# Playing the rest of each staggered walk in the order of the data flow

**Trace summary.** The page is one execution under the profiler, slowest core; times in us unless marked ns, Lnnn a source line. Parts: engine busy times, 40 slices in busy tenths (PEclk is TensorE's granted clock), DMA queues, the critical chain, the costliest instruction groups (busy, mean ns, idle before and its releaser), DMA issues. The chain is left out here.

```text
span 5059.4 us, 129078 instructions
## 1 busy us (share of the span) xinstructions
PE 3990.2 (79%) x23072; PEld 2947.8 (58%) x23073; DVE 3561.9 (70%) x12501; ACT 3055.4 (60%) x6864; POOL 3126.2 (62%) x3248
## 2 busy tenths in 40 slices
PE   6967776777699996777779999978886277777777
PEld 2334444776677774444457777767775255555555
DVE  9989886665488885666646666667775267777777
ACT  6925553766577774666656666656675155555555
POOL 0047776777677756655546566457673777777770
PEclk9989998998899998999989999999998589989999
DMA  0023333766566655777768888768886466666664
GB/s 23 0 59 101 105 101 98 219 216 198 156 191 201 202 188 190 244 240 240 236 197 262 253 256 258 242 220 275 273 282 215 113 191 195 195 198 196 199 198 137
DMA packets 613680, 956.78 MB, mean 189 GB/s; under 512 B 100096, under 2 KB 255888, under 8 KB 613584
## 3 DMA queue, kind: packets, MB, share of 16 engines
q1 hardware_dynamic: 494848, 746.65, 43.4%
q0 software_dynamic: 100672, 181.64, 15.0%
q10 hardware_dynamic: 18064, 27.47, 1.5%
HBM read 517.00 MB, written 438.38 MB: 189 GB/s over the span
## 5 line engine op out<-in xcount | busy, mean ns | idle before, releaser
L588 POOL DMA_INDIRECT M<-table_a,six x1176 | 1128.8, 960 | 506.9 <-issue 319.9
L1031 PE MATMUL banks<-M,OH 128*128 x7840 | 1119.1, 296 | 310.4 <-DVE OH L1422 124.1
L1031 PEld LDWEIGHTS banks<-M,OH 128*128 128x128 f32 x7840 | 1009.8, 200 | 354.7 <-issue 344.1
L588 POOL DMA_INDIRECT M<-table_b,six x784 | 800.3, 1021 | 362.1 <-issue 203.7
L681 ACT ACTIVATE AG<-banks x1176 | 633.5, 590 | 474.2 <-PE banks L1031 451.9
L578 POOL DMA_INDIRECT edges_by_block<-pack,pos_i x392 | 376.9, 962 | 416.2 <-DVE pos_i L1307 301.6
L698 ACT ACTIVATE HO<-H,BI,SC 128x128 f32 (+1 forms) x1176 | 483.9, 482 | 115.0 <-DVE BI L1469 98.1
L1422 DVE TENSOR_TENSOR OH<-banks,dstrel 128x1024 f32<-128x1024 f32 x392 | 478.4, 1221 | 59.9 <-PE banks L1031 48.8
L708 ACT ACTIVATE SD<-MV,epsc 128x4 f32<-128x4 f32 x490 | 145.7, 297 | 581.7 <-DVE MV L1491 300.4
L588 POOL DMA_INDIRECT M<-table_pairs,dix x392 | 413.0, 1053 | 119.5 <-issue 100.9
L588 POOL DMA_INDIRECT M<-table_pairs,six x392 | 378.7, 966 | 128.2 <-issue 112.8
(11 more groups left out here) (319 smaller groups left out, 8385.3 us busy)
## 6 DMA issues: line engine op xcount, KB each, us to landing
XZ<-state SPq DMA_DIRECT2D x490, 256.0 KB
table_a<-T SPq DMA_DIRECT2D x294, 256.0 KB
state<-T SPq DMA_DIRECT2D x294, 256.0 KB
state<-H SPq DMA_DIRECT2D x196, 256.0 KB
own_products<-T SPq DMA_DIRECT2D x98, 512.0 KB
table_pairs<-T SPq DMA_DIRECT2D x98, 512.0 KB
M<-messages SPq DMA_DIRECT2D x98, 512.0 KB, 4.4
XZ<-in_x SPq DMA_DIRECT2D x194, 256.0 KB
```

Of the source, the lines that this page charges most:

```text
L588: nc.gpsimd.indirect_dma_start(out=M[:, slot, :], out_offset=None, in_=table, in_offset=bass.IndirectOffsetOnAxis(ap=idx, axis=0)).then_in ...
L1031: last = mm(banks[:, ds(sums_at[k], P)], OH[:, b * US + k, :], source[:, ds(rows_at[k], P)], start=False, stop=False, skip_group_check=True)
```

**Timings so far.**

| what | measured |
|---|---|
| median of 3 runs | 5063.67 us (5058.39 to 5070.7) |
| profiled execution | 5061.24 us, its span 5059.4 us |
| busy: PE / DVE / ACT / POOL | 79% / 70% / 60% / 62% |
| mean granted TensorE clock | 0.937 |
| one window of the last walk on PE (L1031, two runs of eight matmuls) | 5004.81 to 5006.95 us |
| one-hot tiles of a window (DVE L1422), mean of one | 1221 ns |
| copy of four turned blocks (ACT L681, HT), mean of one | 590 ns |
| POOL idle at L597 until the next table is stored | 73.7 us at the longest |

**Computes.**

```python
h = relu(layernorm(x)); x = x + gcn(h)            # two convolutions, one by one
h = relu(layernorm(x)); x = x + (concat(h, mean(h[src] by dst)) @ W.T + b)
h = relu(layernorm(x)); x = x + sage(h)           # two convolutions, hidden 256
h = relu(layernorm(x))
m = gelu([h[src], h[dst], edge_weight] @ We1 + be1) @ We2 + be2
u = gelu([h, segment_sum(m, dst)] @ Wu1 + bu1) @ Wu2 + bu2
x = x + layernorm(h + u, gamma, beta)
```

**Modification.** Each part may carry a third value, its depth: the time at which it works on group g, counted in groups, is g + depth (the lag where none is given). The written-out slots ahead of the loop and the loop stay as they were. What is left past the loop is sorted by g + depth, ties by the order of the parts, and played in that order. Every engine does its own sorting.

```diff
-    most = max(lag for lag, _ in parts)
+    parts = [part if len(part) == 3 else (*part, part[0]) for part in parts]
+    ends = sorted((g + depth, k, g) for k, (lag, _, depth) in enumerate(parts) for g in range(GROUPS - lag, GROUPS))
+    most = max(lag for lag, _, _ in parts)
...
-    for n in range(GROUPS, GROUPS + most):
-        for lag, do in parts:
-            if n - lag < GROUPS:
-                do(*divmod(n - lag, 2))
+    for _, k, g in ends:
+        parts[k][1](*divmod(g, 2))
```

Two of the stages, walk 2's to 3's groups (d = 2) and the fourth walk, by engine (ACT, PE, DVE):

```diff
-            staggered(act, [(4, normed(2, None)), (1, sums(1)), (3, deviations(2, (s_pre, at(2, "pre")))), (4, turned(2)), (5, product(2))])
+            staggered(act, [(4, normed(2, None), 1.2), (1, sums(1), -0.8), (3, deviations(2, (s_pre, at(2, "pre"))), 1.0), (4, turned(2), 1.9), (5, product(2), 2.5)])
...
-            staggered(act, [(6, product(4)), (0, step_tiles), (1, sums(3)), (4, hidden4)])
+            staggered(act, [(6, product(4), 2.2), (0, step_tiles), (1, sums(3), -0.8), (4, hidden4, 1.2)])
...
-            staggered(pe, [(0, walk(3)), (3, hidden4), (4, out4)])
+            staggered(pe, [(0, walk(3)), (3, hidden4, 0.5), (4, out4, 1.5)])
...
-            staggered(dve, [(4, summed_rows), (4, stats), (4, variances), (0, onehots(1)), (4, roots), (4, offsets),
-                            (6, added(2, lambda i, b: [q(Z4(i, b))], sv, "sv"))], chain, 2)
+            staggered(dve, [(4, summed_rows, 0.3), (4, stats, 0.4), (4, variances, 0.5), (0, onehots(1)), (4, roots, 1.1), (4, offsets, 1.15),
+                            (6, added(2, lambda i, b: [q(Z4(i, b))], sv, "sv"), 2.55)], chain, 2)
...
-            staggered(dve, [(0, onehots(3)), (6, added(4, lambda i, b: [q(XB[:, b, :])[:, 2 * h:2 * h + 2, :] for h in range(2)], sv, "sv")), (4, hidden_sums), (2, pre4), (5, based4)], chain, 1)
+            staggered(dve, [(0, onehots(3)), (6, added(4, lambda i, b: [q(XB[:, b, :])[:, 2 * h:2 * h + 2, :] for h in range(2)], sv, "sv"), 2.2), (4, hidden_sums, 0.9), (2, pre4, 0.3), (5, based4, 1.9)], chain, 1)
```

The stage of the last walk (SyncE, ACT, PE, DVE; L is LEADE):

```diff
-            staggered(sp, [(LEADE + 3, load6), (0, store_edges), (5, load_edges), (LEADE + 5, late6), (LEADE + 7, store6)])
+            staggered(sp, [(LEADE + 3, load6, -1), (0, store_edges), (5, load_edges, -5), (LEADE + 5, late6, 0.1), (LEADE + 7, store6, 2.6)])
...
-            staggered(act, [(1, messages), (LEADE + 5, hidden6), (LEADE + 2, copied6), (LEADE, sums(5)), (LEADE + 6, deviations(6, (s_fin, 0))), (LEADE + 3, turned(6))])
+            staggered(act, [(1, messages, -20), (LEADE + 5, hidden6, 1.2), (LEADE + 2, copied6, -1), (LEADE, sums(5), -4), (LEADE + 6, deviations(6, (s_fin, 0)), 1.9), (LEADE + 3, turned(6), 0.2)])
...
-            staggered(pe, [(0, walk(5)), (3, turn_rows(6, T1)), (4, hidden6), (5, out6)])
+            staggered(pe, [(0, walk(5)), (3, turn_rows(6, T1), 0.5), (4, hidden6, 0.7), (5, out6, 1.3)])
...
-            staggered(dve, [(0, edges6), (L + 6, updated), (L - 1, onehots(5)), (L + 7, final)], chain, 4)
+            staggered(dve, [(0, edges6), (L + 6, updated, 1.5), (L - 1, onehots(5), -4.5), (L + 7, final, 2.0)], chain, 4)
```

More of the change, by code:

```diff
@@ L105, in staggered @@
     for n in range(2 * first):
-        for lag, do in parts:
+        for lag, do, _ in parts:
             if n >= lag:
@@ L450, in store1 @@
                 sp.dma_start(states[1][2 * i + b], T2[:, b, :]).then_inc(sv[b], 16)
-            staggered(sp, [(1, load1), (3, store1), (5, placed(1, tabs[1], T1, (s_t1, "t1"), st))])
+            staggered(sp, [(1, load1, 0), (3, store1, 0.5), (5, placed(1, tabs[1], T1, (s_t1, "t1"), st), 2.5)])
             kept(1, "sv", sv)
-            staggered(sp, [(1, loaded(2, states[1], XB, (s_row, "row"), in_)), (5, placed(2, tabs[0], T1, (s_t1, "t1"), st)), (5, whole_rows(2, states[2], T2, (s_t2, "t2"), sv))])
+            staggered(sp, [(1, loaded(2, states[1], XB, (s_row, "row"), in_), -1.2), (5, placed(2, tabs[0], T1, (s_t1, "t1"), st), 2.7), (5, whole_rows(2, states[2], T2, (s_t2, "t2"), sv), 2.8)])
             kept(2, "sv", sv)
@@ L470, in load_own @@
                 sp.dma_start(SX[:, b, :], own_d[g][:, W4:2 * W4]).then_inc(in_[b], 16)
-            staggered(sp, [(3, placed(3, tabs[1], HO, (s_ho, "ho"), st)), (0, loaded(3, states[2], XB, (s_row, "row"), in_)),
-                           (2, whole_rows(3, states[3], H, (s_var, "var"), sv)), (6, store_own)])
+            staggered(sp, [(3, placed(3, tabs[1], HO, (s_ho, "ho"), st), 1.8), (0, loaded(3, states[2], XB, (s_row, "row"), in_)),
+                           (2, whole_rows(3, states[3], H, (s_var, "var"), sv), 0.9), (6, store_own, 5)])
             def placed5(i, b):
@@ L491, in scales4 @@
                 sp.dma_start(ES[:, b, :], rdr_row.rearrange("(g j) p -> g (j p)", j=Q4)[ds(g, 1), :].broadcast_to([P, W4])).then_inc(rl[b], 16)
-            staggered(sp, [(0, scales4), (1, load_own), (3, loaded(4, states[3], XB, (s_t2, "t2"), late)),
-                           (5, placed(4, tabs[0], T1, (s_t1, "t1"), st)), (5, whole_rows(4, states[4], T2, (s_t2, "t2"), sv))])
+            staggered(sp, [(0, scales4), (1, load_own, 0), (3, loaded(4, states[3], XB, (s_t2, "t2"), late), 0.4),
+                           (5, placed(4, tabs[0], T1, (s_t1, "t1"), st), 2.3), (5, whole_rows(4, states[4], T2, (s_t2, "t2"), sv), 2.35)])
             kept(4, "sv", sv)
-            staggered(sp, [(0, loaded(5, states[4], XB, (s_row, "row"), in_)), (1, whole_rows(5, states[5], H, (s_var, "var"), sv)),
-                           (3, placed5)])
+            staggered(sp, [(0, loaded(5, states[4], XB, (s_row, "row"), in_)), (1, whole_rows(5, states[5], H, (s_var, "var"), sv), 0.9),
+                           (3, placed5, 2.7)])
             kept(5, "sv", sv)
@@ L801, in _ @@
             settled(act, 0)
-            staggered(act, [(0, sums(0)), (2, turned(1)), (1, normed(1, Z)), (3, product(1))])
+            staggered(act, [(0, sums(0)), (2, turned(1), 1.7), (1, normed(1, Z), 1.0), (3, product(1), 2.3)])
             settled(act, 1)
-            staggered(act, [(4, normed(2, None)), (1, sums(1)), (3, deviations(2, (s_pre, at(2, "pre")))), (4, turned(2)), (5, product(2))])
+            staggered(act, [(4, normed(2, None), 1.2), (1, sums(1), -0.8), (3, deviations(2, (s_pre, at(2, "pre"))), 1.0), (4, turned(2), 1.9), (5, product(2), 2.5)])
             def own_first(i, b):
@@ L811, in _ @@
             settled(act, 2)
-            staggered(act, [(1, sums(2)), (5, turned(3)), (3, deviations(3, (s_pre, at(3, "pre")))), (7, own_first), (3, normed(3, None))])
+            staggered(act, [(1, sums(2), -0.8), (5, turned(3), 2.4), (3, deviations(3, (s_pre, at(3, "pre"))), 1.0), (7, own_first, 4.6), (3, normed(3, None), 1.2)])
             def hidden4(i, b):
@@ L832, in _ @@
             settled(act, 3)
-            staggered(act, [(6, product(4)), (0, step_tiles), (1, sums(3)), (4, hidden4)])
+            staggered(act, [(6, product(4), 2.2), (0, step_tiles), (1, sums(3), -0.8), (4, hidden4, 1.2)])
             settled(act, 4)
-            staggered(act, [(4, normed(5, None)), (1, sums(4)), (3, deviations(5, (s_pre, at(5, "pre")))), (4, turned(5)), (5, product(5)), (4, turned_stored(5, h5_d))])
+            staggered(act, [(4, normed(5, None), 1.2), (1, sums(4), -0.8), (3, deviations(5, (s_pre, at(5, "pre"))), 1.0), (4, turned(5), 1.9), (5, product(5), 2.5), (4, turned_stored(5, h5_d), 2.6)])
             def messages(i, b):
@@ L1034, in walk @@
                 return do
-            staggered(pe, [(0, walk(0)), (3, products(1, w2[:, :])), (2, turn_rows(1, HO))])
-            staggered(pe, [(0, walk(1)), (4, products(2, wlT[:, :, :].rearrange("p k d -> p (k d)"))), (3, turn_rows(2, HO))])
+            staggered(pe, [(0, walk(0)), (3, products(1, w2[:, :]), 2.0), (2, turn_rows(1, HO), 1.5)])
+            staggered(pe, [(0, walk(1)), (4, products(2, wlT[:, :, :].rearrange("p k d -> p (k d)")), 2.1), (3, turn_rows(2, HO), 1.7)])
             def own3(i, b):
@@ L1046, in own3 @@
                 last.then_inc(s_own, 1)
-            staggered(pe, [(0, walk(2)), (4, turn_rows(3, HO)), (6, own3)])
+            staggered(pe, [(0, walk(2)), (4, turn_rows(3, HO), 1.9), (6, own3, 3.2)])
             def hidden4(i, b):
@@ L1067, in out4 @@
                 last.then_inc(s_mm, 1)
-            staggered(pe, [(0, walk(3)), (3, hidden4), (4, out4)])
-            staggered(pe, [(0, walk(4)), (4, products(5, we1[:, :, :].rearrange("p k d -> p (k d)"))), (3, turn_rows(5, HO))])
+            staggered(pe, [(0, walk(3)), (3, hidden4, 0.5), (4, out4, 1.5)])
+            staggered(pe, [(0, walk(4)), (4, products(5, we1[:, :, :].rearrange("p k d -> p (k d)")), 2.1), (3, turn_rows(5, HO), 1.7)])
             def hidden6(i, b):
@@ L1452, in _ @@
             link(v.tensor_scalar(dstT[:, :], node, 2.0, 1.0, ALU.mult, ALU.add))
-            staggered(dve, [(0, onehots(0)), (2, pre1), (2, biased1)])
+            staggered(dve, [(0, onehots(0)), (2, pre1, 0.5), (2, biased1, 0.2)])
```

(6 more changed lines are left out.)

**Outcome.** Run time went up by 1.2%.

The changed kernel took 5129.28 us (median of 8 runs, 5123.49 to 5140.99) against 5066.49 us for the kernel before: a ratio of 1.0124, interval 1.0111 to 1.0137, so 62.8 us slower. The profiled execution's span is 5125.8 us against 5059.4 us.

What follows compares the result with a forecast made beforehand. The prediction held that the last walk decides: five rings at 37 us, a first wait of about 4 and perhaps 2 lost after window 97 gave +43, shaded for drain gains to 5102 us, range 5066 to 5132.

Steps and rivals of the forecast that it cites:

- The ring through one-hots and sums: Last walk, windows 92 to 97: work that overlapped becomes one chain through TensorE, ScalarE and VectorE; five turns cost 37 us.
- The length of the ring: Last walk: one turn from walk to one-hots sums to 14.2 us, with handovers about 14.6, in place of 7.24.
- The first stalled window: Last walk, window 92: the first wait for one-hots costs about 4 us.
- The earlier drains: Between walks, where the next gathers wait for the last table rows: gains and losses together about zero.
- The drain behind the fourth walk: TensorE idles only 1.69 us before its last product; a scaling now waits for an addition, a few us lost.
- the drains that were to gain a few us: Normalising drains between walks: the addition moves into the gap before the reciprocal, a few us won.
- The drain past window 97: After the last walk: near 7 us a group again, no gain, perhaps 2 us lost.
- a sum of +43: Whole kernel: all terms together cost 43 us, before a little was taken off for drains between the walks.

**Why the direction was right and the size too small.**

**The main cause.** In the last walk, what VectorE and ScalarE have left past their loops still feeds TensorE inside its loop, for windows 92 to 97. The new order on those two engines puts instructions that TensorE needs at once behind instructions that wait for TensorE's latest products. The windows then run one after the other, about 18.7 us apart instead of 7.2, and windows 91 to 97 take 110.4 us instead of 43.4: +67.0 us, where the whole kernel lost 62.8 us. With the last walk alone back in its old order the kernel took 5062.51 us and that stretch 43.4 us. With only three items of the last walk moved (one-hots ahead of the next update, GELU and turned copy ahead of the window's sums, deviations behind both) it took 5056.84 us and 44.5 us, where the kernel before took 5070.46 us on the same chip: with these three put right, the new order is 0.25% faster than the old one.

**The forecast as a whole.** It put the change at 38 us lost, 5102 us; 62.8 us were lost, and 5129.28 us lies 2.7 us inside the upper end of its range. The direction and the place follow from its reasoning. That the time still fell inside owes to the width of the range and not to the sum, of which two terms were too small and one ring was missing.

**The ring through one-hots and sums.** The forecast: a window's one-hots stand behind the update of the group whose output products TensorE has just made, and those products need a GELU and a turned copy that stand behind the sums of the window before. Forecast as the cause, and shown: TensorE waits about 3.5 us for one-hots and 3.8 us for the turned copy in each of the six windows, and moving only the one-hots one place earlier or only the sums one place later brought the stretch to 82.5 or 82.9 us. Both are in-order effects: neither instruction lacks its input, they stand in line. The Trainium skill says in "PSUM — Partial Sum Buffer", section "Engine vs sequencer instructions", that the queues of ScalarE and VectorE are strictly first in, first out; the traces agree, with a GELU held up behind a 7.84 us wait for variances that it does not need (in the kernel with one-hots and sums both moved).

**The length of the ring: this step was too small.** The forecast summed it to 14.6 us at the durations seen in the busy kernel; it measured 18.7 us. The cycles were 18.2 to 19.3 us long. The terms, from the one at 5029.87 us, the longest: the walk with its handover 3.8 us where 2.1 was put, hidden and output products 7.4 where 5.0 was put (5038.21 to 5045.63; 6.7 on the mean of the five cycles), the transposition 0.9 which was left out of the sum, all the rest as summed. The two big terms are nearly all clock: granted 0.72 on the mean over these windows against 1.00 before, with the same eight matmuls at 1.92 and 1.10 us. In every cycle TensorE waits twice, the matmuls behind each wait run at the lower level, 1.2 GHz, and its share of the ring grows. The forecast had taken all its durations from rows at the full clock. So five cycles cost 5 x (18.7 - 7.2) = 57 us where 37 was forecast.

**The first stalled window.** Forecast at 4 us, measured at 9.6 us: window 92 came 16.8 us after window 91 (4956.96 to 4973.78) instead of 7.2. TensorE waited there not for the one-hots alone (3.53 us) but also 4.05 us for a GELU, which stood behind a 3.99 us wait of the deviations, the square roots of the variances. With the deviations alone put later this window came after 12.6 us.

**Only one ring was seen: a step that was missing.** The forecast had the deviations nowhere in its ring. With one-hots and sums both moved the kernel still took 5098.09 us, its windows 13.6 us apart, because GELU and copy stood behind the deviations of the group before. Cutting this second ring alone wins back nothing that the times tell, as moving the deviations alone left 5132.22 us, but with the first ring cut on both engines it kept half of the loss (30.3 us of 62.8). It already set the pace with the one-hots alone put earlier, where ScalarE waited 8.31 us for variances before the window's sums. So the 82.5 us of that kernel do not measure what is left of the first ring. The load of another activation table lies in either ring. The Trainium skill gives 1283 ns for it in "ScalarE: Activation LUTs", section "What ACT_TABLE_LOAD costs"; the traces agree, with 1.28 us each. They do not show the 1380 ns of a drain that the same section adds per switch: the load ran from 5034.78 to 5036.06 us, and the GELU started at 5036.08.

**The earlier drains.** Forecast as about zero, and so they are: GpSimd's waits for the five tables sum to 266.1 us against 268.2 us, and with the last walk in slot order the kernel's ratio to the one before is 0.9993 (0.9983 to 1.0002). The parts came out less well. The drain behind the fourth walk (walk 3) lost 7.0 us, as forecast in direction. Of the drains that were to gain a few us by an addition moved into a gap, those behind walks 1 and 4 gained 2.6 and 2.8 us. The one behind walk 2, whose stage has no such addition, gained most, 8.5 us, and the one behind walk 0 lost 4.8 us. No run takes these two apart, so their causes are open. In six more traces of kernels with the new order GpSimd waited 56.7 to 58.6 us behind walk 2, 80.7 to 82.4 behind walk 3 and 29.5 to 32.0 behind walk 0, so these three differences are real; behind walk 1 it waited 37.8 to 41.3 us against 41.1 before, so the gain there may be none.

**The drain past window 97.** Forecast as about 7 us a group as before and perhaps 2 us lost, measured as 3.8 us lost (54.6 to 58.4 us). But the loss belongs to the ring, and the drain itself gained. The first output product behind window 97 came 14.6 us after that window's start instead of 6.2, and from it to the end the changed kernel took 43.8 us instead of 48.4. With the three items moved the drain starts without a stall, and the stretch took 49.2 us, 5.4 less than before. Here the forecast missed a gain. The last output products, before (sixteen matmuls: two groups together) and with the three items moved:

```profile
5042.16 2.05 PE L1088 MATMUL banks<-wu,H 128*128 128x128 f32 x16
```

```profile
5033.87 1.16 PE L1088 MATMUL banks<-wu,H 128*128 128x128 f32 x8 [0.78 <-ACT H L846]
...
5040.86 1.16 PE L1088 MATMUL banks<-wu,H 128*128 128x128 f32 x8 [0.78 <-ACT H L846]
```

In the new order they come 7.0 us apart to the end; before, 7.3 to 8.9 us, and the group before the last had to wait for the last one's hidden products.

The terms together: -4.4 + 67.0 + 3.8 = 66.4 us on the two spans, against a sum of +43 that the forecast then shaded to +38.

**What to carry to other kernels.**

Code past one engine's loop is not past the others' loops: where stages run with lags, find the slot that each other engine is in before reordering it. For every pair that swaps places, ask whether the one now in front waits for something that the one behind feeds; on an in-order engine that closes a ring, and a ring costs its whole length per turn. Rings can be stacked, the slower hiding the next: after cutting one, read the waits again before calling the cause settled, and price TensorE's part of a ring at the clock that the ring leaves it.

**What the runs showed of the hardware.**

TensorE was 61% busy in the stalled windows (56.99 of 93 us), and its granted clock there was 0.72 on the mean. The distance of the windows alone does not give the clock: with both items moved and the windows 13.6 us apart it was 0.75, with the one-hots alone earlier and 13.8 us apart 0.87. With the windows 7.4 us apart it was 1.00.

In the stalled cycles the matmuls right behind each wait of 3.4 to 3.8 us ran at the lower level (2.07 us for eight of L1031, against 1.14). The level rose again within each cycle: the output products at its end took 1.16 us, as before. In the first stalled window the fall itself can be seen:

```profile
4963.58 1.15 PE L1079 MATMUL banks<-ident,H 128*128 128x128 f32 x8 [4.05 <-ACT H L846]
4964.57 1.69 PE L1080 MATMUL banks<-H,wu 128*128 128x512 f32 x2
4966.06 1.92 PE L1081 MATMUL banks<-HT,wm 128*128 128x512 f32 x2
```

The eight matmuls right behind the 4.05 us wait still ran at the higher level (1.15 us, against 1.10), and only those behind them slowed down (1.69 and 1.92 us, against 1.02). So of the 11.5 us that each cycle grew, about 4 us on the mean (1.7 in the walk, 1.7 in the products, 0.5 in the transposition) were a slower engine and not waiting.
